# A decoder layer's last cross-attention: one PSUM bank per step, and LayerNorm transposes spread over its units

### What is the reference?

```python
# x: (4, 512, 1024) f32, ctx: (4, 64, 256) f32, mask: (512, 64)
x = x + self_attention(layernorm(x), Wq, bq, Wk, bk, Wv, bv)   # causal, 32 query heads, 16 KV heads, head size 32
x = x + cross_attention(layernorm(x), ctx, ctx, mask)          # 32 query heads, 8 KV heads, 64 keys, no projections
x = x + ffn(layernorm(x))                                      # NF4 weights, silu(g) * u, 1024 -> 3584 -> 1024

def cross_attention(q, k, v, mask):                            # q (b, 512, 1024), k and v (b, 64, 256)
    scores = einsum('bsgrd,btgd->bgrst', xq, xk) / sqrt(32) + mask
    return einsum('bgrst,btgd->bsgrd', softmax(scores), xv)
```

### Which lines change?

The last cross-attention now uses one bank each for scores (LS_BANK 4), transposes (LT_BANK 5), outputs (LO_BANK 6) and LayerNorm transposes (LN_BANK 7), in place of two each. So the waits of TensorE move one unit closer: scores of unit x wait for the mask of x-1, a transpose of x-1 for the low half of x-2, the weighing of x-2 for the reading of x-3. The LayerNorm of row tiles 1 to 3 is spread by a table, LATE_ROWS, which gives the turn of the statistics, of the normalisation and of the first of the two transposed halves; the halves of a tile are taken in two successive turns, at the end of TensorE's and ScalarE's turn, and the low half at the start of VectorE's next. Before, tiles 1, 2 and 3 were transposed whole in turns 0, 1 and 2, ahead of the scores.

The buffers move into one class, some of them as slices of one tensor ("arena"); var_eps and rstd become parts of one tensor, and q_rows and k_rows are declared with 128 partitions in place of 97, of which the same rows are used. The code outside the last cross-attention issues the same instructions. Its lines move left by one level since the block is opened by the caller; the diff leaves that and the renaming of buffers out.

```diff
...
+class Memory:
...
+        arena = sb("arena", [P, 14360], FP32)
...
+        self.p_h = carve([P, 2, CHUNKS, HALF], FP16)
+        self.kx_h = carve([P, KVX, 4 * TC], FP16)
...
@@ -262,21 +304,44 @@
         return None
 
 
+    def turned_into(what, b, i):
+        if what == "cross":
+            return x2T if b < B - 1 else xT[:, i, :, :, :]
+        return x1T
+
+
     def turn_bank(s):
         return PROJ_BANK + 1 - s % 2
 
     LN_ORDER = [("first", 0, i) for i in range(QT)]
     LN_ORDER += [turn_in(s) for s in range(TO) if turn_in(s)]
-    LN_ORDER += [("cross", B - 1, rt) for rt in range(QT)]
+
+    LATE_ROWS = [(("cross", B - 1, 0), (-2, -2, None)), (("cross", B - 1, 1), (-1, 0, 1)),
+                 (("cross", B - 1, 2), (2, 3, 4)), (("cross", B - 1, 3), (4, 5, 6))]
+    LN_ORDER += [at for at, turns in LATE_ROWS]
+    LATE_SLOTS = {at: n % 2 for n, (at, turns) in enumerate(LATE_ROWS)}
     LN_AT = {at: n for n, at in enumerate(LN_ORDER)}
-    FIRST_ORDER = [at for at in LN_ORDER if at[0] == "first" and at[1] > 0]
-    TURNED_BY = [sum(LN_AT[at] <= LN_AT["first", b, QT - 1] for at in FIRST_ORDER) for b in range(B)]
+    RAW_ORDER = [at for at in LN_ORDER if at[0] == "first" and at[1] > 0]
+    TURNED_BY = [sum(LN_AT[at] <= LN_AT["first", b, QT - 1] for at in RAW_ORDER) for b in range(B)]
+
+
+    def late_rows(stage, n):
+        return [at for at, turns in LATE_ROWS if turns[stage] == n]
+
+
+    def late_halves(n):
+        return [(at, n - turns[2]) for at, turns in LATE_ROWS if turns[2] is not None and n - turns[2] in (0, 1)]
+
+
+    LS_BANK, LT_BANK, LO_BANK, LN_BANK = 4, 5, 6, 7
 
 
     def xn_slot(what, b, i):
         if what == "first":
             return i % 2 if b == 0 else 1
-        return 0 if b < B - 1 else i % 2
+        if (what, b, i) in LATE_SLOTS:
+            return LATE_SLOTS[what, b, i]
+        return 0
 
     def x1_slot(rt):
         return rt % 2
...
@@ -514,11 +580,10 @@
             .then_inc(last_loaded(QT - 1)[0], 16)
         lay_values(B - 1)
         for rt in range(QT):
-            sp.wait_ge(x_added, NX * (B - 1) + 4 * (rt + 1))
-            sp.dma_start(dram["x2"][B - 1, P * rt:P * rt + P, :], last_row[rt])\
-                .then_inc(x2_stored[rt % 2], 16)
-        for slot in range(2):
-            sp.wait_ge(x2_stored[slot], 16 * 2 * B)
+            sp.wait_ge(x_added, LATE_X + 4 * (rt + 1))
+            sp.dma_start(dram["x2"][B - 1, P * rt:P * rt + P, :], last_row[rt]).then_inc(last_stored, 16)
+        sp.wait_ge(x2_stored[0], 16 * 2 * (B - 1))
+        sp.wait_ge(last_stored, 16 * QT)
 
     @block.gpsimd
     def _(pool):
@@ -608,21 +673,21 @@
         ln_root(LN_AT["cross", B - 1, 0])
         add_cross(LATE_X - 1, x_row[:, 1, :])
         ln_root(LN_AT["cross", B - 1, 1])
-        for n in range(NX + 2):
+        for n in range(NX + 3):
             x = LATE_X + n
-            if n in (0, 1):
-                ln_root(LN_AT["cross", B - 1, n + 2])
             if n < NX:
                 shift(x, p32[:, x % 3, :])
-            if n >= 2:
+            if 2 <= n < NX + 2:
                 if (n - 2) % 4 == 0:
                     pool.wait_ge(*last_loaded((n - 2) // 4))
                 add_cross(x - 2, last_row[(n - 2) // 4])
+            for at in late_rows(0, n):
+                ln_root(LN_AT[at])
 
     @block.tensor
     def _(pe):
 
-        turned_in = {PROJ_BANK: 0, PROJ_BANK + 1: 0}
+        turned_in = {PROJ_BANK: 0, PROJ_BANK + 1: 0, LN_BANK: 0}
 
         def ln_turn(at, half, dst, free=()):
             what = LN_ORDER[at]
@@ -827,35 +892,32 @@
                     project(kind_in(s), k)
 
         def last_cross():
-            def turn(rt, half):
-                ln_turn(LN_AT["cross", B - 1, rt], half, PROJ_BANK + half)
-
             pe.wait_ge(x_low, LATE_X - 1)
             x_turn(LATE_X - 1, T_BANK + XT_OF, s32[:, (LATE_X - 1) % 2, :])
-            turn(0, 0)
-            turn(0, 1)
+            for half in range(2):
+                ln_turn(LN_AT["cross", B - 1, 0], half, PROJ_BANK + half)
             pe.wait_ge(x_read, LATE_X - 1)
             x_weigh(LATE_X - 1, XO_BANK, px_h, px_l)
             for n in range(NX + 2):
                 x = LATE_X + n
-                if n in (0, 1, 2):
-                    turn(n + 1, 0)
-                    turn(n + 1, 1)
                 if n < NX:
                     rt = n // 4
                     if n % 4 == 0:
                         pe.wait_ge(ln_low, 2 * LN_AT["cross", B - 1, rt] + 2)
-                    if n >= 2:
-                        pe.wait_ge(x_masked, x - 1)
-                    x_score(x, S_BANK + x % 2, xT[:, rt, :, :, :])
+                    if n == 0:
+                        pe.wait_ge(x_low, LATE_X)
+                    else:
+                        pe.wait_ge(x_masked, x)
+                    x_score(x, LS_BANK, xT[:, rt, :, :, :])
                 if n >= 2:
-                    if n >= 4:
-                        pe.wait_ge(x_read, x - 3)
-                    x_weigh(x - 2, O_BANK + x % 2, p_h[:, x % 2, 0, :], p_l[:, x % 2, 0, :])
+                    pe.wait_ge(x_read, x - 2)
+                    x_weigh(x - 2, LO_BANK, p_h[:, x % 2, 0, :], p_l[:, x % 2, 0, :])
                 if 1 <= n <= NX:
-                    if n >= 3:
-                        pe.wait_ge(x_low, x - 2)
-                    x_turn(x - 1, T_BANK + (x - 1) % 2, p32[:, (x - 1) % 3, :])
+                    if n >= 2:
+                        pe.wait_ge(x_low, x - 1)
+                    x_turn(x - 1, LT_BANK, p32[:, (x - 1) % 3, :])
+                for at, half in late_halves(n):
+                    ln_turn(LN_AT[at], half, LN_BANK, ((x_read, LATE_X),))
 
         pe.wait_ge(selected, 1)
         for i in range(4):
@@ -1001,21 +1063,22 @@
                     cut_w(4 + 2 * (s - FROM) + n)
         act.wait_ge(x_done, LATE_X - 1)
         x_high_part(LATE_X - 1, T_BANK + XT_OF, px_h)
-        for n in range(NX + 1):
+        for n in range(NX + 2):
             x = LATE_X + n
-            if n in (0, 1, 2, 3):
-                if n == 0:
-                    act.wait_ge(proj_done, NP * B)
+            if n == 0:
+                act.wait_ge(proj_done, NP * B)
                 for half in range(2):
-                    ln_high_part(LN_AT["cross", B - 1, n], half, PROJ_BANK + half, xT[:, n, :, :, :])
-            if n >= 1:
+                    ln_high_part(LN_AT["cross", B - 1, 0], half, PROJ_BANK + half, xT[:, 0, :, :, :])
+            if 1 <= n <= NX:
                 if n == 1:
                     act.wait_ge(o_done, NS)
                 if n >= 3:
                     act.wait_ge(x_done, x - 2)
-                x_high_part(x - 1, T_BANK + (x - 1) % 2, p_h[:, (x - 1) % 2, 0, :])
+                x_high_part(x - 1, LT_BANK, p_h[:, (x - 1) % 2, 0, :])
             if n < NX:
                 x_exps(x, p32[:, x % 3, :])
+            for at, half in late_halves(n):
+                ln_high_part(LN_AT[at], half, LN_BANK, xT[:, at[2], :, :, :])
 
     @block.vector
     def _(dve):
@@ -1080,12 +1143,16 @@
 
         def turn_row(at):
             what, b, i = at
-            return xn[:, 1, :] if what == "first" else x_row[:, x1_slot(i), :]
+            if at in LATE_SLOTS and b == B - 1:
+                return last_row[i]
+            return x_row[:, x1_slot(i), :] if what == "cross" else xn[:, xn_slot(*at), :]
 
         def turn_stats(at):
             what, b, i = at
             if what == "first":
-                dve.wait_ge(row_loaded[1], 16 * (2 + FIRST_ORDER.index(at)))
+                dve.wait_ge(row_loaded[1], 16 * (2 + RAW_ORDER.index(at)))
+            elif b == B - 1:
+                dve.wait_ge(*last_loaded(i))
             else:
                 dve.wait_ge(x1_loaded[x1_slot(i)], 16 * x1_count(b, i))
             ln_stats(LN_AT[at], turn_row(at))
@@ -1227,29 +1294,33 @@
                     cut_w(4 + 2 * (s - FROM) + n)
             if s == -1:
                 dve.wait_ge(selected, 8)
-        for n in range(-2, NX + 2):
+        for n in range(-2, NX + 4):
             x = LATE_X + n
-            if n < 2:
-                rt = n + 2
-                at = LN_AT["cross", B - 1, rt]
-                dve.wait_ge(*last_loaded(rt))
-                ln_stats(at, last_row[rt])
-                if n == -2:
-                    x_low_part(LATE_X - 1, T_BANK + XT_OF, px_h, px_l)
-                ln_normal(at, last_row[rt])
-                if n == -2:
-                    x_out(LATE_X - 1, XO_BANK)
-            if 0 <= n < 4:
+            if n == -2:
+                at = ("cross", B - 1, 0)
+                turn_stats(at)
+                x_low_part(LATE_X - 1, T_BANK + XT_OF, px_h, px_l)
+                ln_normal(LN_AT[at], turn_row(at))
+                x_out(LATE_X - 1, XO_BANK)
+            if n == 0:
                 for half in range(2):
-                    ln_low_part(LN_AT["cross", B - 1, n], half, PROJ_BANK + half, xT[:, n, :, :, :])
```

(230 more changed lines are left out.)

1803 lines of the change are left out of this document (829 added, 974 removed).

### Where does the old version spend its time?

How to read it: one execution, slowest core, us unless ns; L and a number is a source line. 1 busy time by engine, 2 the same in 40 slices (tenths; PEclk the granted TensorE clock), 3 DMA queues, 4 the chain that set the end, 5 groups by cost and what they waited for, 6 DMA issues and landing times.

```text
span 2753.2 us, 48569 instructions
## 1 busy us (share of the span) xinstructions
PE 2455.3 (89%) x17864; PEld 1337.1 (49%) x17864; DVE 1808.7 (66%) x3004; ACT 1634.6 (59%) x2998; POOL 1529.3 (56%) x1363
## 2 busy tenths in 40 slices
PE   5899999999974415999999999999997897999999
PEld 3566777677754302444444444444443333444444
DVE  4566678767675676877777777777777666555511
ACT  3466666666662255677777777777776555444400
POOL 2356677767773467777777777777775222222200
PEclk9999999999987756999999999999999999999999
DMA  5243433332322211222222222223224533333231
GB/s 195 79 144 100 126 116 119 106 123 92 86 70 60 92 64 55 68 90 88 81 90 87 85 89 92 88 88 91 89 88 141 193 101 113 106 99 103 85 112 75
DMA packets 226461, 273.21 MB, mean 99 GB/s; under 512 B 37680, under 2 KB 148784, under 8 KB 226224
## 3 DMA queue, kind: packets, MB, share of 16 engines
q1 hardware_dynamic: 226224, 270.10, 31.3%
HBM read 194.91 MB, written 73.40 MB: 97 GB/s over the span
## 4 chain that ended last, share of the span: by engine, by line
PE 45%; POOL 4%; DVE 4%; issue 3%; ACT 2%; DMA 1%; DVEq 0%; ACTq 0%; POOLq 0%; SPq 0%
PE f_ps L1705 29%; PE f_ps L1737 16%; POOL quarter L1572 1%; DVE f_ps L1943 1%; ACT line L1765 1%; DVE line L1943 1%; DVE quarter L1954 1%; POOL fw L1588 1%; DMA codes<-in_codes 1%; ACT f_ps L1762 1%; POOL h_box L1601 1%; POOL w_sum L1580 0%; DMA h_parts<-h_box 0%; POOL c L1607 0%; ACT h_box L1837 0%
## 5 line engine op out<-in xcount | busy, mean ns | idle before, releaser
L1705 PE MATMUL f_ps<-fx,fw 128*128 128x512 f16 x4704 | 1023.4, 380 | 19.3 <-ACT c L1818 8.4
L1705 PEld LDWEIGHTS f_ps<-fx,fw 128*128 128x128 f16 x4704 | 459.8, 98 | 582.1 <-issue 19.6
L1943 DVE TENSOR_TENSOR f_ps<-f_ps,line 128x512 f32<-128x512 f32 x800 | 507.9, 692 | 272.0 <-ACT line L1765 151.3
L1765 ACT ACTIVATE line<-codes 128x512 f32<-128x512 int32 x1008 | 555.1, 616 | 15.1 <-DVE line L1943 7.6
L1572 POOL TENSOR_TENSOR quarter<-quarter,scales 128x512 f32<-128x512 f32 x168 | 213.7, 1272 | 550.8 <-DVE quarter L1954 550.8
L533 POOL TENSOR_TENSOR p_l<-p,p_h 128x512 f16<-128x512 f32 x320 | 369.3, 1162 | 231.6 <-ACT p_h L946 231.0
L938 ACT ACTIVATE p<-bank 128x512 f32<-128x512 f32 x320 | 190.9, 597 | 260.3 <-PE bank L734 258.8
L1116 DVE TENSOR_REDUCE block_max<-bank 128x4 f32<-128x512 f32 x320 | 219.2, 688 | 187.5 <-PE bank L705 185.2
L1737 PE MATMUL f_ps<-fx,fw 128*128 128x512 f16 x1188 | 265.9, 385 | 21.1 <-DVE fx L2043 10.6
L2043 DVE SCALAR_TENSOR_TENSOR fx<-f_ps,fx 128x1024 f32<-128x1024 f32 x70 | 84.9, 1221 | 239.3 <-PE f_ps L1737 229.2
L675 PE MATMUL bank<-xT,w_h 128*128 128x512 f16 x720 | 221.6, 390 | 10.8 <-POOL vx_h L603 10.8
(11 more groups left out here) (177 smaller groups left out, 4610.4 us busy)
## 6 DMA issues: line engine op xcount, KB each, us to landing
codes<-in_codes SPq DMA_DIRECT2D x168, 256.0 KB, 2.6
scales<-in_scales SPq DMA_DIRECT2D x336, 128.0 KB, 2.9
h_parts<-h_box SPq DMA_DIRECT2D x112, 256.0 KB, 2.3
nat_parts<-nat SPq DMA_DIRECT2D x48, 256.0 KB, 2.0
q_rows<-nat_parts SPq DMA_DIRECT2D x96, 128.0 KB, 2.8
fw<-h_parts SPq DMA_DIRECT2D x27, 448.0 KB, 4.1
fx<-h_parts SPq DMA_DIRECT2D x21, 448.0 KB, 4.0
h<-x SPq DMA_DIRECT2D x18, 512.0 KB, 5.0
```

What stands on the lines that cost most here:

```text
L1705: mm = nc.tensor.matmul(out, fw[:, k % 2, m, w, P * c:P * c + P], fx[:, nb, m, x, HALF * c:HALF * c + HALF], start=(n == 0 and m in (M1, M ...
L1765: op = nc.scalar.activation(out, codes[:, t % 2, :], ACT.Copy, scale=slope, bias=intercept)
L1943: nc.vector.tensor_tensor(other if n == LUT - 2 else held, held, other, ALU.max).then_inc(lut, 1)
```

### What were the times without the change?

| | before |
|---|---|
| device time, median of 3 runs | 2750.77 us (2747.87 to 2757.08) |
| the profiled execution: its time / its span | 2754.97 us / 2753.2 us |
| TensorE busy | 2455.3 us (89%) |
| VectorE busy | 1808.7 us (66%) |
| ScalarE busy | 1634.6 us (59%) |
| GpSimd busy | 1529.3 us (56%) |
| TensorE clock granted, mean | 0.95 of full speed |
| TensorE busy and clock, 860 to 880 us | 7.29 us, 0.59 |
| TensorE busy and clock, 880 to 900 us | 12.50 us, 0.74 |
| TensorE busy and clock, 900 to 920 us | 12.26 us, 1.00 |

### What was predicted before the run?

In the last cross-attention TensorE is short of work and a chain over all engines sets the pace. 5.6 us of start less about 0.5 drain and 1.5 lower-clock transposes gave 3.5 us gained: 2747.5 us, range 2740 to 2756.

### What happened to the run time?

About level: a run takes 0.26% less time than it did.

| | before | after |
|---|---|---|
| device time, median of 14 runs | 2751.98 us | 2745.26 us |
| lowest to highest | 2746.12 to 2757.08 us | 2737.37 to 2751.91 us |
| ratio after / before, 95% interval | | 0.9974 (0.9964 to 0.9985) |
| span of the profiled execution | 2753.2 us | 2745.3 us |

A forecast was written before the change was run, and what follows sets the result against it.

The forecast's parts named there:

- The earlier start: Start of the last cross-attention: low halves about 4.5 us earlier, scores about 1 us less behind them; first unit 5.6 us earlier.
- The 16 units are no shorter: Last cross-attention, 15 intervals between unit starts: about 56 to 58 us, as long as before.
- The reason given: Six units with late halves: each low half waits for ScalarE, free about 3.2 us after a mask; such a unit takes 4.6 us.
- The price of single banks: Last cross-attention: weighing unit x-2 waits for the reading of x-3, adding 0.14 to 0.2 us a unit, so 3.13.
- The strongest way to the other side: Last cross-attention: TensorE at the lower clock through 16 units, single-bank waits add 1 us each: 2763 us; chance of slower 0.07.
- the drain: End of the last cross-attention, after its last mask: about 0.5 us taken off the 5.6 us gained at the start.
- transposes at the lower clock: Transposes on TensorE, last cross-attention: about 1.5 us taken off the 5.6 us gained at the start.
- the seven forecast at 3.13 us each: Seven of the 15 intervals in the last cross-attention, with the single-bank wait counted in: 3.13 us each.
- the fourth: Fourth of the 15 intervals in the last cross-attention, the one counted apart from the six with late halves: 3.6 us.

### Why was the prediction right on the start, and what it mis-sized?

The forecast was 2747.5 us, range 2740 to 2756, a gain of 3.5 us in the last cross-attention; the kernel took 2745.26 us. In the traces the stretch from the read of batch 2's last output to the read of the very last output became 5.16 us shorter. A unit below is one row tile's group of 8 heads; the 16 units begin each with a mask on VectorE.

**The cause.** The gain comes from spreading the LayerNorm work of row tiles 1 to 3 over the last cross-attention, where they had been transposed whole ahead of the first scores. With all else of the change kept and only this undone, the kernel took 2753.12 us, ratio 1.0006 (0.9997 to 1.0016), in place of 2745.26 us, ratio 0.9974 (0.9964 to 0.9985), and the stretch from the last output of batch 2 to the end was 78.86 in place of 69.45 us. The other parts show no gain: with only the new placement that stretch was 74.25 us (before 74.61) and the whole time 0.9991 of before (0.9983 to 1.0000), and with one bank in place of two the stretch was 3.66 us (spread turns) or 4.61 us (whole turns) longer.

**The earlier start.** Forecast: the first mask comes 5.6 us earlier, as only one row's statistics and no transposes of row 1 stand ahead of it. Right, in both parts: the low halves of the first row came 4.58 us earlier (forecast 4.5) and the scores stood 1.26 us less behind them (forecast 1). The first mask followed the last output of batch 2 by 4.80 us, before by 10.64: 5.84 us.

**The 16 units are no shorter.** Forecast: the 15 intervals from mask to mask take 56 to 58 us, as before. Right: 57.23 us, before 56.90. This is where much of the gain of the spread went. Taking out two halts of 8.51 and 7.81 us put in six intervals of 4.3 to 5.3 us. The forecast gave them 4.6 us each and 1 us for statistics, 28.6 us in all; they took 27.95 us. The reason given, that in each of the six VectorE waits for ScalarE's high half of the row with the next mask behind that, holds for only part of them. The waits were 0.31, 0, 0, 0.41, 1.13 and 1.14 us; in the third interval (4.72 us) VectorE didn't idle at all and was held by its own work, the next row's statistics among it. So that the sum fits is in part luck. Where the wait was long it did count: with the low half moved to the end of VectorE's turn and a bank for each half, the sixth to eighth intervals fell from 12.94 to 10.32 us at the same full clock, while the second to fifth grew from 18.22 to 19.74 us.

**The price of single banks.** Forecast: 3.13 us a unit, 0.14 to 0.2 more, as weighing now waits for the read of the output before. At the full clock it was 3.05 against 2.93, 0.12 more: somewhat less than forecast. The release by the read is in the trace, and it closes a loop of 3.05 us: weighing at 915.79 us, transposes 916.16, high half 916.89, low half 917.52, read 918.36, next weighing 918.84. Such waits keep TensorE from writing a bank that another engine reads; the Trainium skill, in "PSUM — Partial Sum Buffer", section "PSUM bank collisions raise a hardware error", says that the hardware doesn't hold one engine back for the other there, so a kernel must. No run here shows that.

**The lower clock.** The strongest way to the other side was a TensorE that stays at the lower clock through all units, with waits on single banks of 1 us a unit: 2763 us. A piece of it came: from 897 to 912 us the granted clock was 0.50, that is 1.2 GHz, and four intervals were 3.8 us long. At the full clock the first of them would be 3.38 and the others 3.05 us, as in the kernel with one bank and the low half last, so the lower clock cost about 2.7 us, an estimate from these lengths. Six scores took 1.49 us there and 0.82 us at the full clock. The Trainium skill, in "TensorE: Matmul & The Clock Gate", section "Wait — 56ns, not 53.3ns?", has matmuls start every N / 1.2 GHz at the lower clock and every N / 2.4 GHz plus 2.5 ns at the full one; for these 256 columns that gives, as an estimate, 213 and 109 ns. The trace agrees: (1.49 - 0.42) / 5 = 214 ns and (0.82 - 0.27) / 5 = 110 ns, where 0.42 and 0.27 us are what the last matmul itself takes.

**The sum.** The mis-sized terms are what was taken off. From the 5.6 us of the start the forecast took 0.5 us for the drain (from the last mask to the last read) and a further 1.5 us for transposes at the lower clock, and came to 3.5 us. In fact 5.84 us of start, less 0.33 for the intervals and 0.35 for the drain, left 5.16 us. So the 1.5 us were the term most in error: beside start and drain the stretch lost only 0.33 us. The lower clock did cost about 2.7 us, but in later intervals: the seven forecast at 3.13 us each, 21.9 us, took 23.8 us. The late-half intervals and the fourth, 1.04 us shorter than forecast, paid for about half of that difference. The profiles differ by 7.9 us in all, so another 1.87 us lie ahead of this stretch and 0.87 us behind it. They belong to single executions: with the changed kernel's order but the former placement, the part ahead was again short (last output of batch 2 at 854.36 us against 858.54). The medians differ by 6.7 us, with an interval of 4 to 10 us; 5.16 us lies in it, and so nearly does 3.5.

**Open.** Of the 3.66 us between one and two banks with spread turns, the first eight intervals hold nothing (33.41 and 33.39 us), the last seven 2.93 us (23.82 and 20.89) and the drain 0.70 us (7.42 and 6.72). The lower clock is about 2.7 of the 2.93 us, which leaves some 0.2 us to the banks; what the drain owes to either isn't separated. A kernel with single banks also kept the full clock from 897 to 912 us (the one with the low half last and two banks for the halves, at 1.00), so single banks alone don't always bring the lower clock. What made it fall in one profile and not in the other wasn't found.

### What carries over to other kernels?

In a chain over several engines, look first at what stands ahead of its first link: preparing the first tile only and spreading the rest took 5.84 us off the start here, at 0.33 us over the following 15 units. Spread work has a price at the place where it is put. Behind another engine's last step it can cost a wait (up to 1.14 us, in four of the six units here). A bank shared by its two halves can hold up, through the order of one queue, work that doesn't use the bank: with the low half last, one shared bank gave 62.38 us for the 15 intervals and two banks 53.48 us. Before a wait gets the blame for a long interval, see whether it is there in every one: in two of the six there was none. Where the effect is 0.2% and runs differ by 0.5%, measure the stretch that changed between two events of the trace, and check the rest with one more kernel before giving it a cause.

### What did the runs show of the hardware?

In this light load the granted clock of TensorE was not the same from one kernel to the next: from 897 to 912 us 1.00 before, 0.50 in the changed kernel, and 1.00 in the kernel with the low half last and two banks, while TensorE was at work in each of the units. What it had done just before doesn't tell the first two apart: from 880 to 897 us it was busy 10.61 of 17 us before (granted clock 0.70) and 10.68 us in the changed kernel (0.90). A unit of the chain takes 3.05 us at 2.4 GHz and 3.79 us at 1.2 GHz with single banks. Programs with the same instructions ahead of the last cross-attention reached it up to 6.3 us apart (853.32 to 859.66 us).
